# Two streams of mixture-of-experts rounds on one core: gathers of the first two batches wait for fewer expert tiles, and the table of shifted ranks is made anew

### What is the reference?

```python
x = L0_attn_x                                             # (8, 512, 128)
x = x + 0.5 * _L0_ffn_ref(_layernorm(x), ...)             # 24 experts, top 2
x = x + _L0_attn_ref(_layernorm(x), ...)                  # linear attention, 16 heads
x = x + 0.5 * _L0_ffn_ref(_layernorm(x), ...)
x = x + 0.5 * _L1_ffn_ref(_layernorm(x), ...)             # 8 experts, top 2, and a shared one
x = x + _L1_attn_ref(_layernorm(x), ...)                  # causal attention
x = x + 0.5 * _L1_ffn_ref(_layernorm(x), ...)

# _L0_ffn_ref, what counts here
top_val, top_idx = lax.top_k(xf @ gate_w + gate_b, 2)
prob = jax.nn.softmax(top_val, axis=-1)
# every expert: h = gelu(xf @ w1e + b1e); y = h @ w2e + b2e; acc += ce * y
```

### What does the change do?

A gather of batch 0 or 1 after a 24-expert round waits for the `y` stores of the first 10 of 14 groups: (2048 - 24) // 128 + 24 = 39 tiles can hold the rows of two batches. Its source is cut to those rows. Batches 2 and 3, and every gather after an 8-expert round, wait for all groups as before (14, or the 6 of a team). In the plan a stream's next round starts as soon as its experts are under way, each gather then waiting for its own groups. Twelve entries of `EARLIER` become 25.

```diff
+def groups_needed(p, b):
+    layer = LAYER[p]
+    team, member = divmod(b, layer.members)
+    parts = member // (layer.members // PARTS[p]) + 1
+    pairs = parts * part_tiles(p) * P * TOP_K
+    pages = min((pairs - layer.E) // P + layer.E, layer.tiles)
+    return range(team * layer.groups, team * layer.groups - (-pages // BT))
...
     def combine(self, s, p, b):
         users = [Ev("got", s, p, 2 * b + pair) for pair in range(2)]
+        yield Await([Ev("ystore", s, p - 1, g) for g in groups_needed(p - 1, b)])
         yield Take(self.got, users, 2 * TOP_K)
...
         self.give(self.tensor, turn)
-        yield Await([Ev("ystore", s, p, g) for g in layer.rows(team)])
...
     def round(self, s, p, team):
         yield from self.ranked(self.parts(s, p, team), (2 * p + s, 0))
         yield from self.ranked(self.route(s, p, team), (2 * p + s, 0, team))
-        yield from self.ranked(self.experts(s, p, team), (2 * p + s, 3, team))
+        self.spawn(self.experts(s, p, team), (2 * p + s, 3, team))
...
-EARLIER = {(PE, "ca_k"): 1, (PE, "la_qk"): -1, (PE, "shared2"): -3, (PE, "la_vg"): -3, (VE, "shared2"): -1, (PE, "turn_g"): 1,
-           (VE, "r_share"): 2, (VE, "r_top"): 1, (PE, "split_0"): 3, (PE, "la_second"): -3, (PE, "r_rank"): 0.5,
-           (PE, "ca_out"): 2}
+EARLIER = {(PE, "ca_k"): 1, (PE, "la_qk"): 1, (PE, "shared2"): -3, (PE, "la_vg"): -3, (VE, "shared2"): -1, (PE, "turn_g"): 1,
+           (VE, "r_share"): 3, (VE, "r_top"): -2, (PE, "split_0"): 3, (PE, "la_second"): -3, (PE, "r_rank"): -2,
+           (PE, "ca_out"): 2, (VE, "ca_k"): 1, (PE, "ca_v"): 0.5, (VE, "norm_a"): -0.5, (VE, "ca_q"): 3, (VE, "la_heads"): 3,
+           (VE, "r_page"): -3, (PE, "la_heads"): 0.5, (SC, "ca_v"): -2, (PE, "ca_score"): -2, (PE, "ca_q"): -1,
+           (PE, "shared1"): 0.5, (VE, "la_soft"): -2, (VE, "la_mix"): -0.5, (SC, "la_soft"): 0.5}
...
             def gather(ev):
                 s = ev.s
                 layer = LAYER[ev.p - 1]
-                for n in reversed(layer.rows(layer.team(ev.i))):
+                needed = groups_needed(ev.p - 1, ev.i)
+                source = y_dram[layer][s][layer.team(ev.i)][0:len(needed) * SEQ]
+                for n in reversed(needed):
                     stored = Ev("ystore", s, ev.p - 1, n)
                     g.wait_ge(*y_stored[plan.y.at[stored]].after(stored))
...
-                            d = g.do.indirect_dma_start(got_mem[slot][:, col:col + D], None, y_dram[layer][s][layer.team(ev.i)], at)
+                            d = g.do.indirect_dma_start(got_mem[slot][:, col:col + D], None, source, at)
```

### What does the profiler show before the change?

One profiled execution on the slowest core, in us unless ns is written; L12 is line 12 of the kernel. 1 busy time (PEld: TensorE's weight loads), 2 busy tenths in 40 slices (PEclk: granted clock), 3 DMA queues, 4 the chain that ended last, 5 costly groups with the idle time before them and its releaser, 6 DMA issues.

```text
span 1043.2 us, 26677 instructions
## 1 busy us (share of the span) xinstructions
PE 905.4 (87%) x8696; PEld 789.0 (76%) x8696; DVE 569.7 (55%) x2226; ACT 484.6 (46%) x814; POOL 497.2 (48%) x519
## 2 busy tenths in 40 slices
PE   4757999998999799999999998996899999998670
PEld 2327899976889777899888898883688867888570
DVE  7897500066785065785058400588883888872112
ACT  3333544448634257734345444352528455654320
POOL 0551560271027571035372743577744657277655
PEclk9886999999999899999999999898999999999985
DMA  9765999973578783488895899944658456669982
GB/s 306 242 205 156 300 308 242 237 203 95 123 191 231 187 212 104 118 208 234 218 254 146 209 274 226 230 129 130 153 141 189 124 115 165 142 155 247 258 196 75
DMA packets 278655, 200.19 MB, mean 192 GB/s; under 512 B 146112, under 2 KB 233536, under 8 KB 278400
## 3 DMA queue, kind: packets, MB, share of 16 engines
q1 hardware_dynamic: 262144, 164.90, 63.1%
q0 software_dynamic: 16384, 33.59, 11.2%
HBM read 115.56 MB, written 55.57 MB: 164 GB/s over the span
## 4 chain that ended last, share of the span: by engine, by line
PE 58%; DVE 20%; DMA 8%; issue 5%; ACT 4%; POOL 4%; SPq 1%; DVEq 0%; POOLq 0%; ACTq 0%
PE bank L1425 20%; PE bank L1403 5%; PE bank L1405 5%; PE bank L1404 5%; DMA turned<-rows 4%; PE bank L1291 4%; POOL got L2123 3%; PE bank L1244 3%; DMA got<-y_l,slot_index 3%; PE bank L1263 2%; PE bank L1220 2%; PE bank L1253 2%; PE bank L1422 2%; DVE xn L1708 2%; PE bank L1301 2%
## 5 line engine op out<-in xcount | busy, mean ns | idle before, releaser
L1425 PE MATMUL bank<-second,hid 128*128 128x128 f32 x2560 | 369.7, 287 | 0.0
L2123 POOL DMA_INDIRECT got<-y_l,slot_index x256 | 244.7, 956 | 236.4 <-DMA y_l<-y 114.3
L1425 PEld LDWEIGHTS bank<-second,hid 128*128 128x128 f32 x2560 | 324.7, 195 | 4.7 <-issue 3.0
L2103 POOL DMA_INDIRECT rows<-rows_sent,slot_index x192 | 187.8, 978 | 282.2 <-issue 167.7
L1575 ACT ACTIVATE hid<-bank 128x512 f32<-128x512 f32 x320 | 189.7, 597 | 280.4 <-PE bank L1405 266.0
L1403 PE MATMUL bank<-turned,blocks_l 128*128 128x128 f16 x1280 | 239.7, 222 | 41.1 <-DMA turned<-rows 31.2
L1921 DVE SCALAR_TENSOR_TENSOR x_res<-got,share,x_res 128x128 f32<-128x128 f32 x256 | 77.4, 348 | 319.5 <-DMA got<-y_l,slot_index 312.9
L1405 PE MATMUL bank<-turned,blocks_l 128*128 128x128 f16 x1280 | 239.8, 223 | 0.0
L1404 PE MATMUL bank<-turned,blocks_l 128*128 128x128 f16 x1280 | 239.1, 222 | 0.0
L1403 PEld LDWEIGHTS bank<-turned,blocks_l 128*128 x1280 | 127.6, 100 | 55.4 <-issue 52.7
L1404 PEld LDWEIGHTS bank<-turned,blocks_l 128*128 x1280 | 127.1, 99 | 8.9 <-issue 5.9
(11 more groups left out here) (208 smaller groups left out, 1215.6 us busy)
## 6 DMA issues: line engine op xcount, KB each, us to landing
second<-in_w_dram SPq DMA_DIRECT2D x243, 256.0 KB, 5.3
y_l<-y SPq DMA_DIRECT2D x104, 256.0 KB
second<-in_w_dram SPq DMA_DIRECT2D x192, 128.0 KB
got<-y_l,slot_index POOLq DMA_INDIRECT x256
rows<-set SPq DMA_DIRECT2D x1, 3584.0 KB, 14.9
rows<-set SPq DMA_DIRECT2D x7, 512.0 KB, 6.4
rows<-rows_sent,slot_index POOLq DMA_INDIRECT x192
hid<-in_w_dram SPq DMA_DIRECT2D x9, 256.0 KB, 5.2
```

The source lines that it names most:

```text
L1425: m = t.do.matmul(out, hid[:, at], second[:, at], start=False, stop=(c == C - 1))
L2103: d = g.do.indirect_dma_start(rows_dram[s], at, rows[:, 2 * D * i:2 * D * i + 2 * D], None)
L2123: d = g.do.indirect_dma_start(got_mem[slot][:, col:col + D], None, y_dram[layer][s][layer.team(ev.i)], at)
```

### How long did it take before?

| what | before |
|---|---|
| time, median of 3 runs | 1048.32 us (1047.94 to 1048.72) |
| profiled execution: its span | 1043.2 us |
| VectorE busy | 569.7 us (55%) |
| ScalarE busy | 484.6 us (46%) |
| GpSimd busy | 497.2 us (48%) |
| TensorE busy in the first 120 us | 80.4 us |
| chain that ended last, by engine | PE 58%, DVE 20%, DMA 8%, issue 5%, ACT 4%, POOL 4% |

### What was predicted before the run?

TensorE was taken to bound the kernel, busy 905.4 of 1043.2 us. From 1048.3 us, 8 less for idle time, 1 less for clock and 2 more for shared DMA queues gave 1041 us, range 1028 to 1054 us.

### What happened to the run time?

About level: a run takes 0.48% less time than it did.

| kernel | median | runs | ratio to before, 95% interval |
|---|---|---|---|
| before | 1048.73 us (1042.27 to 1054.35) | 20 | |
| changed | 1043.39 us (1034.34 to 1049.37) | 20 | 0.9952 (0.9933 to 0.9972) |

The account below looks back on a forecast made before the run.

Parts of the forecast that it names:

- TensorE bounds the kernel: Whole kernel: TensorE is busy 905.4 of 1043.2 us, so a new order can win only from 138 us of idle time.
- The first gather comes about 27 us sooner: Gathers after the experts: waiting for four of 14 groups fewer is about 27 us of expert work.
- An earlier gather by itself moves work and saves none: The 27 us of expert work before the first gather: TensorE was busy throughout, so starting it earlier saves nothing.
- it pays where TensorE then waits less: VectorE and the next round's norms overlap expert tiles, instead of TensorE waiting for xn (37.2 us) or fetched rows (31.2 us).
- 8 us less idle time in the middle: Between the first 120 us and last 83 us, about 56 us idle: a quarter of the rest, say 8 us less.
- the 68 us of waits: TensorE's waits for xn (37.2 us) and fetched rows (31.2 us), part of them in the start and the tail.
- 1 us of clock: In the middle: 1 us more gained because the clock stays up.
- 2 us lost to DMA queues: Gathers sharing the DMA queues with the y stores and fetches: perhaps 2 us lost.
- The sum, 1041 us: Whole kernel: 1048.3 - 8 - 1 + 2 = 1041 us.
- The tail left as it is: Last 83 us, 41.7 us of it idle: no change counted, since new ranks may shift it either way by several us.
- The strongest way to a slower end: Last round: streams arrive together, leaving vector work and gathers exposed; one more 11.3 us wait would give 1057 us.
- the chance of slower: Whole kernel slower by over 0.2%: chance 0.26.

### Why the prediction came out right in its time and only partly in its reasons

The main cause, first. The narrower wait lets rows of the first two batches be gathered while the last four groups of the experts still run, and the kernel is faster only because two things were changed together that each lose alone. In the changed kernel the wait enters through the build-time plan and makes a new order of all engines. With the old rank table that order costs 3.0% (1074.14 us); the new table without the wait costs 2.0% (1065.52 us); the new table with the wait, to which it is fitted, gives 0.5% (1043.39 us, 0.9952 of before). Rows that come early are worth more than that by themselves: with the order of every engine left alone, only the wait narrowed and the pacing of those gathers dropped, the kernel took 1036.29 us, 12.4 us under before by the medians and 9.1 us by the ratio (0.9913, 0.9881 to 0.9945). Pacing is a second wait of each gather, for the TensorE step that the plan has ahead of it. Dropping it alone, with all 14 groups waited for, gave 0.2% (0.9976), and narrowing the wait alone gave nothing (1.0012).

- **TensorE bounds the kernel, and only its idle time can be won.** Right for the most part: every profile has it busy 85 to 87% of the span. What it left out is that the clock moves busy time as well: the same 8,696 matmuls took 905.4 us in the profile of before (clock 0.954) and 914.6 us in that of the changed kernel (0.944).
- **The first gather comes about 27 us sooner.** Nearly right: 23.2 and 26.5 us in two profiles of the changed kernel (from 199.3 to 176.1 and 172.7 us after the start), 28.3 us with the order of before and those gathers unpaced. The 114.3 us that gathers waited for stores went to 4.0 us, but 62.7 us of waiting for TensorE steps came in, by the pacing, which the prediction did not mention. In the order of before the pacing decides: with the narrow wait and the pace kept, the kernel took 1.0012 of before (0.9988 to 1.0035), and the first gather started at 200.3 us.
- **An earlier gather by itself moves work and saves none; it pays where TensorE then waits less for `xn`, the normalised rows that VectorE writes, or for fetched rows.** The first half is wrong: it argued from the 27 us ahead of the first gather, in which TensorE was busy throughout. The second half names the right place for the early rows alone: in the unchanged order TensorE's waits for `xn` at 120:960 went from 11.4 to 6.9 us, and the stretch from the 33rd scatter to the 65th, with the same matmuls, from 193.6 to 189.8 us; a second kernel with early rows in that order has 6.4 and 189.6 us, and two without them 11.8 to 11.9 and 192.9 to 195.6 us. In the changed kernel it came out otherwise: at 120:960 the waits for `xn` rose to 18.0 us (16.9 in a second profile), and those for fetched rows fell from 13.9 to 4.7 us (4.2).
- **8 us less idle time in the middle.** Not seen: at 120:960, where the clock was 0.98 in all of them, TensorE stood idle for 56.3 us before and for 56.1 and 54.6 us in the two profiles of the changed kernel. The working does not give the 8 either. Of the 68 us of waits for `xn` and for fetched rows, 25.8 + 3.5 us lie in the first 120 us and 13.7 behind 960 us, so 25.3 were left to win from, and a quarter of that is 6 us (a quarter of 56 is 14).
- **1 us of clock, 2 us lost to DMA queues that the gathers share with the `y` stores and fetches.** Neither was measured apart. Profiles of one order differ by more than 1 us from the clock: with the order of before, the stretch from the 65th scatter to the 97th took 149.1 to 152.3 us in five kernels, and the two shortest were one with early rows and one without. The page of the profile has gathers and scatters in a queue of their own (33.59 MB) beside that of stores and fetches (164.90 MB), so what they share is the 16 engines behind both.
- **The sum, 1041 us.** It is within 2.4 us of the measured 1043.39 us, and that is luck as far as its terms go: the gain of early rows is 9 to 12 us and not 8, and the order has a cost of its own that the sum has no term for, 31 us with the old table by the ratio, which the new table more than makes good.
- **The tail left as it is.** For the changed kernel this held: from the last scatter to the end 76 and 79 us in its two profiles against 76, with 48 gathers in all. The reason given, that new ranks may shift it either way, was right and too mild.
- **The strongest way to a slower end: both streams reach their last round together and leave gathers with nothing to hide them.** More gathers are left at the end when the wait comes without the table; that this is because the streams draw level is not shown. Then 64 gathers in place of 48 stand behind the last scatter, that stretch takes 96.9 us in place of 76.2, and the kernel takes 1074 us, worse than the 1057 us that were named (which the prediction's numbers do not give: 1041 + 11.3 is 1052, 1048.3 + 11.3 is 1060). The single entry for VectorE's share of the causal queries keeps it off in part: without that entry 56 gathers are left there and the kernel takes 1060.68 us. So the chance of slower rested on something real; the forecast could not tell from a profile which side the table would fall on.

The Trainium skill, "TensorE: Matmul & The Clock Gate", Part 1 (The HAM clock gate), says that the chip grants TensorE's array half or full rate by how busy it has lately been. The traces agree as far as they go: in the stretch 345:360 of the kernel before, TensorE was busy 8.24 of 15 us and the granted clock was 0.66, and in full stretches such as 172:199 it was 1.00. The same part reckons the penalty of the ramp at under 1% of a typical kernel's span. No run here shows that penalty by itself: the mean granted clock, 0.944 to 0.957 in the 20 executions of the changed kernel, covers idle stretches too.

What stays open: where in the changed kernel its 5 us arise, since neither of its two profiles is shorter than that of before; what the plan's earlier start of the next round does apart from the narrower wait, as no run has one without the other in the plan; and how much the pace still costs the changed kernel. Without the pace it took 0.9917 of before (0.9886 to 0.9948), with it 0.9947 (0.9917 to 0.9977) on another chip.

### What carries over to other kernels?

Before a wait is narrowed, ask what else holds the same instruction: here a pacing wait stood right behind it, and in the old order narrowing without freeing it changed nothing (1.0012 of before). When a kernel's order is made by a scheduler with tuned priorities, try the new dependence first in the old order, where its worth is seen alone; the gain that came with the new order and the retuned table was the smaller one. Here priorities tuned for one set of dependences lost with another, 2 to 3% either way: wait and table had to be judged as a pair, and by chip times, which came out up to 16.5 us worse than the plan said. Before a priced wait is taken as winnable, split it by stretch: of the 68 us of waits that the forecast drew on, 43 stood in the start and the tail.

### What did the runs show of the hardware?

The same program spreads by 1.4%, and the granted clock goes with it: of 20 executions of the changed kernel the shortest (1034.34 us) had a mean clock of 0.957 and the longest (1049.37 us) one of 0.944, and a straight line through the 20 gives 9.7 us for each 0.01. That is nearly twice what the change is worth, so a pair of single profiles can have the wrong sign, as the two here did. Which of clock and time drives the other the line does not say, and the spread is not the same for every kernel: nine executions with the narrow wait and those gathers unpaced, in the old order, lay within 4.2 us at clocks of 0.950 to 0.957, and eight with no gather paced within 3.3 us. Why is open. Two executions of one program differ from the start: in the first 120 us of two profiles of the changed kernel TensorE was busy 86.6 us for 497 matmuls at a clock of 0.86, and 84.0 us for 520 at 0.87.

An indirect gather of 128 rows of 512 bytes kept GpSimd busy for 0.95 us, and in a row of them one started every 1.25 us. So the 48 gathers behind the last scatter of the kernel before fill 60 of the 76 us to its end, and 16 more, as the wait without the table leaves there, are worth 20 us by that pitch, where the stretch grew by 20.7. The longest single wait of TensorE was 11.3 us.
